# FP4 rounding constants in one bitwise pass, one table for exp and ln from the top, and new engine orders behind the middle

**Profile.** The page is one execution under the profiler, slowest core; times in us unless marked ns, Lnnn a source line. Parts: engine busy times, 40 slices in busy tenths (PEclk is TensorE's granted clock), DMA queues, the critical chain, the costliest instruction groups (busy, mean ns, idle before and its releaser), DMA issues.

```text
span 648.6 us, 8583 instructions
## 1 busy us (share of the span) xinstructions
PE 577.9 (89%) x2315; PEld 352.1 (54%) x2315; DVE 538.7 (83%) x1650; ACT 532.1 (82%) x1060; POOL 411.4 (63%) x468
## 2 busy tenths in 40 slices
PE   4679999999999999899999999999986897668764
PEld 2336656655655665555565666565544455356553
DVE  7595878778678778988878888789999999999993
ACT  3979898899889889989999976879888869966521
POOL 6344554643754654868655577787769796685582
PEclk9789999999999999999999999999997999879976
DMA  9200000000000010000000000000000000000002
GB/s 267 64 1 2 1 6 15 1 29 1 0 22 0 2 30 0 1 6 0 2 0 2 0 2 2 0 2 0 2 1 2 0 1 1 0 18 18 16 18 65
DMA packets 13103, 9.63 MB, mean 15 GB/s; under 512 B 960, under 2 KB 11648, under 8 KB 13056
## 3 DMA queue, kind: packets, MB, share of 16 engines
q1 hardware_dynamic: 13056, 9.09, 4.8%
HBM read 6.99 MB, written 2.10 MB: 14 GB/s over the span
## 4 chain that ended last, share of the span: by engine, by line
PE 44%; DVE 28%; ACT 15%; issue 6%; POOL 5%; DMA 1%; POOLq 0%; SPq 0%; DVEq 0%; ACTq 0%
PE bank L990 11%; PE bank L927 6%; PE bank L945 4%; PE bank L962 4%; DVE res L1270 3%; PE bank L955 3%; PE bank L979 3%; PE bank L981 3%; PE bank L980 3%; ACT L619 3%; PE bank L1086 2%; ACT rT L590 2%; PE bank L950 2%; DVE amax L1655 2%; DVE qx L1589 2%
## 5 line engine op out<-in xcount | busy, mean ns | idle before, releaser
L979 PE MATMUL bank<-x1h,w1h 128*128 128x512 f32 x128 | 84.8, 662 | 2.8 <-DVE x1l L1421 1.7
L333 POOL TENSOR_SCALAR ve<-mv 128x4 f32<-128x4 f32 x32 | 16.3, 508 | 96.8 <-DVE mv L1408 96.5
L990 PE MATMUL bank<-rT,iT 128*128 128x512 f32 x128 | 65.4, 592 | 0.0
L990 PE MATMUL bank<-hS,iT 128*128 128x512 f32 x128 | 65.4, 592 | 0.0
L1388 DVE BATCH_NORM_STATS2 st<-bank 128x6 f32<-128x128 f32 x128 | 28.4, 284 | 33.3 <-PE bank L927 33.3
L590 ACT ACTIVATE hS<-bank,vb_sb 128x512 f32<-128x512 f32 x64 | 43.9, 688 | 14.6 <-PE bank L981 14.4
L1149 PE MATMUL bank<-wguT,xT 128*128 128x352 f32 x128 | 44.8, 486 | 11.5 <-DVE rT L1648 9.4
L981 PE MATMUL bank<-x1h,w1l 128*128 128x512 f32 x128 | 50.4, 394 | 0.0
L980 PE MATMUL bank<-x1l,w1h 128*128 128x512 f32 x128 | 50.4, 394 | 0.0
L590 ACT ACTIVATE rT<-bank,vb_sb 128x512 f32<-128x512 f32 x64 | 44.1, 689 | 3.7 <-PE bank L981 3.6
L1149 PEld LDWEIGHTS bank<-wguT,xT 128*128 128x128 f32 x128 | 24.1, 201 | 27.9 <-issue 14.1
(11 more groups left out here) (272 smaller groups left out, 1870.9 us busy)
## 6 DMA issues: line engine op xcount, KB each, us to landing
res<-in_x SPq DMA_DIRECT2D x8, 256.0 KB, 5.2
iT<-in_w SPq DMA_DIRECT2D x8, 256.0 KB, 2.8
out_x<-res SPq DMA_DIRECT2D x8, 256.0 KB, 2.3
iT<-in_wa SPq DMA_DIRECT2D x4, 193.5 KB, 3.1
q_sb<-in_q SPq DMA_DIRECT2D x2, 256.0 KB, 4.4
s_sb<-in_s SPq DMA_DIRECT2D x2, 256.0 KB, 5.3
iT<-in_wo SPq DMA_DIRECT2D x4, 64.0 KB, 2.0
wgu_sb<-in_wgu SPq DMA_DIRECT2D x2, 128.0 KB, 4.6
```

What stands on the lines that cost most here:

```text
L979: pe.matmul(bank[c % 2][:], hi, x1h[n % 2][:], start=True, stop=False)
L990: mm = pe.matmul(bank[2][:], w2s[n // NB % 2][:, c * P:(c + 1) * P], hq4[c][:], start=(c == 0), stop=(c == K - 1))
```

**Starting point.**

| | before |
|---|---|
| median of 3 runs | 648.63 us (647.33 to 649.62) |
| the profiled execution's own time | 650.39 us |
| its span | 648.6 us |
| TensorE matmul busy | 577.9 us (89%) |
| VectorE busy | 538.7 us (83%) |
| ScalarE busy | 532.1 us (82%) |
| GpSimd busy | 411.4 us (63%) |
| TensorE busy from 40 to 440 us | 395.54 of 400 us |
| VectorE busy from 440 us to the end | 191.1 of 208.6 us |
| second pass of h on ScalarE, 128 x 1408, L844 | 1.47 us each, 6 times |
| second pass of h on VectorE, L1680 | 0.89 us each, 2 times |
| subtraction for x on VectorE, 128 x 512, L1625 | 0.68 us where not longer |
| rescaling of x on VectorE, L1634 | 0.68 us where not longer |
| subtraction for h on GpSimd, L498 | 3.17 and 3.39 us, 2 times each |
| rescaling of h on GpSimd, L505 | 2.67 us each, 4 times |
| statistics of an item on VectorE | 4 x 0.28 + 4 x 0.16 = 1.7 us |

**Reference program.**

```python
x = x + _layernorm(_L0_attn_ref(_layernorm(x), ...))   # 4 blocks of linear attention + MLP
x = x + _layernorm(_L0_ffn_ref(_layernorm(x), ...))    # int weights, silu MLP 128-512-128
x = x + _layernorm(_L1_attn_ref(_layernorm(x), ...))   # gated linear recurrence, a scan over 512 tokens
x = x + _layernorm(_L1_ffn_ref(_layernorm(x), ...))    # FP4 gate/up 128-352, silu, FP4 down

# in _L0_attn_ref, per block:
Q = elu(q) + 1; K = elu(k) + 1
KV = einsum('nsh,nsh->nh', K, v); Ksum = sum(K, axis=1)
Z = 1 / (Q * Ksum + 1e-6); V = Q * KV * Z

def fp4_quant_dequant(x):                    # GRID 0 .5 1 1.5 2 3 4 6
    xb = x.reshape(shape[:-1] + (shape[-1] // 16, 16))
    scale = max(max(abs(xb), axis=-1) / 6.0, 1e-12)
    xn = xb / scale
    idx = searchsorted(_MID, abs(xn))
    return GRID[idx] * sign(xn) * scale
```

**Patch.** For the FP4 constants, one pass with AND and then OR on the bits replaces the two passes. The lower limit of the constant, which was a max in the second pass, is taken inside the add and inside the subtract, which become three-operand instructions (scalar, two tensors). No constants for h are computed on ScalarE any more, and all subtractions are on VectorE; rescaling of x is on GpSimd but for item 0, and rescaling of h but for item 7. The weights take 9 steps in place of 10. The list of ScalarE begins with a load of the table that has exp and ln. From about step 20 of the first sublayer on, the lists of all engines and the PSUM bank numbers are new. The part of the diff that matters, with the long lists cut:

```diff
-MAGIC1, MAGIC0 = 0.71875 * 2 ** 22, 1.25 * 2 ** 22
+CLASS, MAGIC, LEAST = 0x40800000, 0x0B400000, 1.5 * 2 ** 22
...
-            copy_in(0); relu_q(0); exp_q(0); copy_in(1); relu_k(0); exp_k(0); relu_q(1); copy_in(2); exp_q(1)
-            relu_k(1); copy_in(3); exp_k(1); log_z(0); exp_z(0); log_z(1); exp_z(1); gelu_table(0); gelu_a(0)
+            exp_table(0); copy_in(0); relu_q(0); exp_q(0); copy_in(1); relu_k(0); exp_k(0); relu_q(1); copy_in(2)
+            exp_q(1); relu_k(1); copy_in(3); exp_k(1); log_z(0); exp_z(0); log_z(1); exp_z(1); gelu_table(0)
...
@@ ScalarE @@
-            def magic_h(n, **by):
-
-                p = n % 2
-                act.wait_ge(s["hand_done"], n + 1)
-                act.wait_ge(s["late_ready"], 3)
-                after(act, by)
-                act.activation(qm[p], qm[p], ACT.Identity, bias=magic0[:], scale=MAGIC1).then_inc(s["hm_done"], 1)
...
@@ def quant_weight(k): @@
                 elif k == 5:
-                    ins = dve.tensor_scalar(m.bitcast(I32), q.bitcast(I32), 0x7F800000, None, ALU.bitwise_and)
+                    ins = magic(m, q)
                 elif k == 6:
-                    ins = dve.tensor_scalar(m, m, 1.0, 1.5 * 2 ** 22, ALU.max, ALU.mult)
+                    ins = lift(q, m, q)
                 elif k == 7:
-                    ins = dve.tensor_tensor(q, q, m, ALU.add)
-                elif k == 8:
-                    ins = dve.tensor_tensor(q, q, m, ALU.subtract)
+                    ins = lower(q, m, q)
...
+            def lift(dst, m, x):
+
+                return dve.scalar_tensor_tensor(out=dst, in0=m, scalar=LEAST, in1=x, op0=ALU.max, op1=ALU.add)
+
+            def lower(dst, m, x):
+
+                return dve.scalar_tensor_tensor(out=dst, in0=m, scalar=LEAST, in1=x, op0=ALU.max, op1=ALU.subtract,
+                                                reverse1=True)
...
-            def exponent(m, x):
-
-                return dve.tensor_scalar(m.bitcast(I32), x.bitcast(I32), 0x7F800000, None, ALU.bitwise_and)
+            def magic(m, x):
+
+                return dve.tensor_scalar(m.bitcast(I32), x.bitcast(I32), CLASS, MAGIC, ALU.bitwise_and, ALU.bitwise_or)
...
             def magic_x(n):
                 p = n % 2
-                step(exponent(qmx[p], qxx[p][:]))
-                step(dve.tensor_scalar(qmx[p], qmx[p], 1.0, 1.5 * 2 ** 22, ALU.max, ALU.mult))
+                step(magic(qmx[p], qxx[p][:]))
...
             def round_x_(n):
                 p = n % 2
-                dve.tensor_tensor(qxx[p][:], qxx[p][:], qmx[p], ALU.add).then_inc(s["qx_done"], 1)
+                lift(qxx[p][:], qmx[p], qxx[p][:]).then_inc(s["qx_done"], 1)
...
-            def exponent_h(n):
+            def magic_h(n):
                 p = n % 2
                 dve.wait_ge(s["h_scaled"], n + 1)
                 if n == 1:
                     dve.wait_ge(s["wo_done"], STEPS)
-                exponent(qm[p], qx[p][:]).then_inc(s["hand_done"], 1)
...
-                dve.tensor_scalar(qm[p], qm[p], MAGIC1, MAGIC0, ALU.mult, ALU.add).then_inc(s["hm_done"], 1)
+                magic(qm[p], qx[p][:]).then_inc(s["hm_done"], 1)
...
@@ end of VectorE's list @@
-            scales_h(7); rescale_h(6); invert_h(7); divide_h(7); exponent_h(7); magic_h(7, hm_done=7); round_h(7)
-            lift_h(7, hs_done=7); rescale_h(7); add_o(4, res_whole=3); add_o(5, res_whole=6); add_o(6, res_whole=7)
-            add_o(7, res_whole=8)
+            gated(7, 3); peak_h(7); scales_h(7); invert_h(7); divide_h(7); magic_h(7); round_h(7); lift_h(7)
+            rescale_h(7, hq_done=7); add_o(2, res_whole=3); add_o(3, res_whole=4); add_o(4, res_whole=5)
+            add_o(5, res_whole=6); add_o(6, res_whole=7); add_o(7, res_whole=8)
```

More of the change, by code:

```diff
@@ L39 @@
 LAST = STEPS - NB
[L40 to L55, removed]
+B_A = (4, 4, 6, 7, 0, 1, 0, 3)
+B_H = (4, 7, 1, 4, 7, 7, 1, 6)
+B_F = ((4, 6, 4, 6), (4, 6, 2, 0), (2, 2, 1, 6), (2, 4, 1, 5), (6, 5, 7, 1), (0, 7, 3, 4), (5, 2, 5, 0), (6, 5, 0, 3))
+B_Z = (4, 0, 6, 1, 1, 6, 0, 3)
+B_Y = (4, 7, 6, 0, 1, 6, 2, 3)
+B_E = (2, 6, 6, 7, 5, 6, 2, 5)
+B_R = (2, 5, 6, 1, 2, 4, 2, 5)
+B_I = (4, 1, 0, 0, 7, 6, 0, 3)
+B_S = (7, 6, 1, 1, 6, 6, 4, 7)
+B_Q = (6, 1, 2, 4, 4, 3, 3, 2)
+B_G = ((6, 4, 5, 2), (1, 1, 4, 6), (7, 6, 7, 3), (4, 3, 7, 6), (3, 4, 4, 6), (3, 5, 3, 7), (3, 5, 3, 5), (2, 7, 7, 5))
+B_U = ((5, 2, 1, 0), (4, 6, 2, 7), (2, 0, 4, 7), (7, 2, 3, 5), (6, 1, 5, 7), (7, 6, 1, 5), (7, 1, 4, 7), (5, 4, 3, 6))
+B_T = ((0, 5, 1), (5, 6, 1), (5, 3, 0), (0, 2, 0), (6, 2, 6), (6, 2, 6), (6, 3, 6), (3, 4, 3))
+B_O = (1, 2, 0, 1, 7, 5, 6, 3)
+B_W = (6, 6, 7)
+B_V = 6
 def sandwich(nc, x, wa, wo, w1, w2, vb, wri, vecs, q1, q2, s1, s2, wgu, wd, out):
@@ L475, in center_x @@
                 affine(n, xc[n % 2], rs_3, "x_normed")
[L477 to L481, removed]
             def rescale_x(n, **by):
@@ L513, in _ @@
[L513 to L517, removed]
@@ new lines, in _ @@
+            ratio_h(0, SUM); inv2(29); ratio_h(1, SUM); gain_h(2, VAR); gain_h(3, VAR); sum2(30); inv_a(4, VAR)
+            ratio_h(2, VAR); inv2(30); ratio_h(3, VAR); sum2(31); inv_d(0, VAR); gain_h(4, SUM); inv_a(5, VAR)
+            inv_2(0, SUM); center_e(0); ratio_h(4, SUM); inv2(31); gain_h(5, SUM); inv_d(1, VAR); inv_a(6, VAR)
+            inv_2(1, VAR); center_e(1); center_h(5, hp_done=5); inv_d(2, VAR); inv_s(0, VAR); gain_h(6, SUM)
+            center_h(6); inv_2(2, SUM); center_e(2); inv_3(0, VAR); center_x(0); inv_a(7, VAR); inv_d(3, SUM)
@@ new lines, in _ @@
+            ratio_h(5, SUM); ratio_h(6, SUM); inv_2(3, SUM); center_e(3); gain_h(7, SUM); inv_s(1, VAR); center_h(7)
+            inv_d(4, SUM); inv_3(1, SUM); center_x(1); inv_2(4, SUM); inv_s(2, SUM); ratio_h(7, SUM)
+            rescale_x(1, xq_done=1); inv_d(5, SUM); inv_3(2, SUM); center_x(2); inv_2(5, VAR); rescale_h(0)
+            center_e(5, e_normed=5); inv_d(6, VAR); inv_s(3, SUM); rescale_x(2); inv_3(3, SUM); center_x(3)
+            restore_res(0); inv_2(6, SUM); center_e(6); inv_s(4, SUM); rescale_x(3); inv_d(7, SUM); rescale_h(1)
@@ new lines, in _ @@
+            inv_3(4, SUM); center_x(4); inv_s(5, SUM); inv_2(7, SUM); inv_o(0, SUM); inv_s(6, SUM); inv_3(5, SUM)
+            rescale_x(4); inv_3(6, SUM); rescale_h(2); inv_s(7, SUM); restore_res(1); rescale_x(5); inv_3(7, SUM)
+            inv_o(1, SUM); rescale_h(3); rescale_x(6); rescale_h(4); rescale_x(7); rescale_h(5); inv_o(2, SUM)
+            rescale_h(6); inv_o(3, SUM); inv_o(4, SUM); inv_o(5, SUM); restore_res(2); restore_res(3); restore_res(4)
+            restore_res(5); restore_res(6); inv_o(6, SUM); restore_res(7); inv_o(7, SUM)
@@ new lines, in _ @@
+            gelu_h(1, 2); gelu_f(0); gelu_h(1, 3); scale1(2); exp_table(0); exp_q(4); scale1(3); relu_k(4); exp_q(5)
+            exp_k(4); relu_k(5); exp_k(5); log_z(4); copy_in(7); exp_z(4); log_z(5); exp_z(5); gelu_table(0)
+            gelu_a(4); gelu_h(2, 0); gelu_b(4); gelu_f(1); gelu_a(5); gelu_h(2, 1); gelu_b(5); relu_q(6)
+            gelu_h(2, 2); relu_q(7); gelu_h(2, 3); scale2(0); gelu_h(3, 0); gelu_h(3, 1); gelu_f(2); gelu_h(3, 2)
+            scale1(4); gelu_h(3, 3); exp_table(0); exp_q(6); scale1(5); exp_q(7); relu_k(6); exp_k(6); relu_k(7)
@@ L681, in _ @@
+            scale2(1); exp_k(7); log_z(6); exp_z(6); log_z(7); exp_z(7); gelu_table(0); gelu_h(4, 0); gelu_a(6)
+            gelu_b(6); gelu_h(4, 1); gelu_f(3); gelu_a(7); gelu_b(7); gelu_h(4, 2); scale2(2); gelu_h(4, 3)
+            relu_q(8); relu_q(9); gelu_h(5, 0); gelu_h(5, 1); gelu_f(4); gelu_h(5, 2); scale1(6); gelu_h(5, 3)
+            exp_table(0); exp_q(8)
             for t in range(2, 8):
@@ new lines, in _ @@
+            gelu_h(22, 2); relu_q(27); gelu_h(22, 3); scale2(20); gelu_h(23, 0); gelu_h(23, 1); gelu_h(23, 2)
+            gelu_f(22); scale1(24); gelu_h(23, 3); exp_table(0); exp_q(26); scale1(25); relu_k(26); exp_q(27)
+            exp_k(26); relu_k(27); exp_k(27); log_z(26); exp_z(26); log_z(27); scale2(21); exp_z(27); gelu_table(0)
+            gelu_h(24, 0); gelu_a(26); gelu_f(23); gelu_b(26); gelu_h(24, 1); gelu_a(27); gelu_h(24, 2); gelu_b(27)
+            scale2(22); gelu_h(24, 3); gelu_h(25, 0); relu_q(28); gelu_h(25, 1); gelu_f(24); gelu_h(25, 2)
@@ new lines, in _ @@
+            gelu_h(30, 3); gelu_h(31, 0); scale2(28); gelu_h(31, 1); gelu_h(31, 2); gelu_f(30); silu_table()
+            silu_y(0, 0); silu_y(0, 1); silu_y(0, 2); scale_h(1); scale2(29); silu_y(0, 3); silu_y(1, 0)
+            center_h(2, hp_done=2); silu_y(1, 1); gelu_table(0); gelu_h(31, 3); copy_z(0); gelu_f(31); silu_table()
+            silu_y(1, 2); square1(4, sq1_done=4); silu_y(1, 3); silu_y(2, 0); scale2(30); square2(0); square1(5)
+            silu_y(2, 1); copy_e(0); center_h(4, hp_done=4); scale_h(3, hT_ready=3); silu_y(2, 2); tanh_r(0)
@@ new lines, in _ @@
+            root_r(3); silu_table(); silu_y(7, 0); silu_g(1, 0); silu_y(7, 1); tanh_i(4); tanh_r(4); silu_y(7, 2)
```

(106 more changed lines are left out.)

273 lines of the change are left out of this document (66 added, 207 removed).

**Effect.** The edit saved 2.5% of the run time.

| | before | after |
|---|---|---|
| median | 648.45 us (4 runs, 647.33 to 649.62) | 632.57 us (4 runs, 631.12 to 632.89) |
| ratio after / before | | 0.975, 95% interval 0.9727 to 0.9774 |
| span of the profiled execution | 648.6 us | 630.8 us |
| VectorE busy | 538.7 us | 526.5 us |
| span less VectorE busy | 109.9 us | 104.3 us |

The change gained 15.9 us where 7.5 were forecast.

The account below looks back on a forecast made before the run. The prediction took a ScalarE chain to bound the start, TensorE to be nearly full from 40 to 440 us, and VectorE to set the pace afterwards. Savings of 5.1 + 1 + 1.5 = about 7.5 us gave 641.0 us, range 636.0 to 645.5.

Parts of the forecast that it names:

- Table loads, 5.1 us: At the start, four activation-table loads on the chain through ScalarE all go, taking 5.1 us off and moving everything behind it.
- VectorE's work even: From about 440 us, VectorE's removed work (about 12 us) and added work (about 12.6 us) roughly cancel.
- VectorE stood idle or stretched for some 20 us; I count 1.5 us more from that: After 440 us, the new order fills gaps in VectorE's some 20 us of idle or stretched time, saving 1.5 us.
- One pass less on the last chain, 1 us: On the final chain, the last block's magic takes one pass, not two in sequence, saving 1 us or more.
- The way to the other side: After 440 us, new lists and banks leave VectorE waiting 8 to 10 us longer: 652 us; slower by over 0.3%: 0.04.

**Why the forecast had the direction and missed the size.**

The forecast was 641 us (636 to 645.5), from three terms: the four table loads (5.1 us), one pass less on the last item's chain (1 us), and fewer gaps and less stretching on VectorE (1.5 us), with VectorE's own work even. The time was 632.57 us.

**Main cause.** VectorE sets the time of the last third, before and after. The new kernel gives it about the same work, but before the change 23 of its instructions after 440 us were stretched by 16.5 us in all while GpSimd ran passes over two tensors, and after it 6 by 5.7 us. Stretched means over 0.3 us longer than the shortest of the same line and shape. These 10.8 us are most of the 12.2 us that VectorE's busy time lost (538.7 to 526.5), and of the 17.8 us between the profiled executions. That such passes hold VectorE up, and that it reaches the end of the kernel, was shown by leaving eight of them out of the old kernel (its output then lacks the mean): VectorE's list was the same, its stretch fell by 4.5 us and the time by 4.5 us. The rest of the 17.8 us is 5.6 us less waiting on VectorE, about 4.1 of it from the table, and some 1.4 us that these two leave.

- **Table loads, 5.1 us: right on their chain, somewhat too large for the kernel.** VectorE reached its next layer norm 5.1 us earlier. Two short instructions there were then held up by GpSimd passes (the eight took 4.21 us in place of 2.13), and the first MLP started 3.5 us earlier. With the table load alone the old kernel had no such stretch there, started the first MLP 4.8 us earlier and gained 2.6 to 5.3 us.
- **VectorE's work even: right.** Counted were 12.0 us removed and 12.6 added. The traces show 12.2 us less busy, of which 10.8 is stretch, which leaves 1.4 us. One price in the count already held stretch: the rescalings of h that leave VectorE were taken at their mean of 1.8 us, where an undisturbed one took 1.63 us. The add and subtract with a maximum inside cost 1.62 us, and AND with OR 0.89 us, as assumed.
- **"VectorE stood idle or stretched for some 20 us; I count 1.5 us more from that": the step that failed.** The mechanism was named, but its room was seen too small and its size was a guess. After 440 us VectorE was idle for 17.5 us and stretched by 16.5, 34 us in all, and stretch alone fell by 10.8 us. The signs were in the profile of before: the division of h had a mean of 1928 ns where the shortest took 1.61 us, and eight subtractions on GpSimd, which go away, took two tensors each. But these explain a part only. With the rounding change and the subtractions on VectorE in the old order the stretch was still 14.4 us and the time the same as before (ratio 1.0013); with the rescalings moved too it was 12.8 us, and the kernel 0.5% slower. In the new order it is 5.7 us, and 6.6 with the old two passes put back. So the larger part is the new order's: GpSimd's large passes lay beside VectorE instructions with two tensors from SBUF for 30.0 us before, 24.1 us with the rounding change in the old order, and 8.8 us after.
- **One pass less on the last chain, 1 us: too small.** From the last maximum over h to the end it was 30.3 us before and 25.1 after. The second pass is 0.9 us of this, four stretched instructions 2.8 us, and the rescaling of item 6, now on GpSimd, 1.6 us. The last two stand in the sums of VectorE already.
- **The way to the other side, new lists that leave VectorE waiting, did not come in the new order, but was real**: with the parts of the change put into the old order by hand VectorE waited 7.8 us longer than with the table alone, and the kernel took 652.1 us.

These runs do not give each part a worth of its own, as they also moved work. One pass in place of two gave nothing in the old order, where eight subtractions came to VectorE along with it. In the new one it was worth 11.8 us, with all sixteen second passes on VectorE. The new order with two passes was at 644.4 us, no better than the old one with the table load (645.3 us): what it saved in stretch paid for the work brought to VectorE. Not separated is how much of the order's effect is the order of the lists and how much the new PSUM banks, and no run had the new order with the old kernel's division of work among the engines.

**What to carry to other kernels.**

Where VectorE sets the pace, compare the mean of each of its groups with the shortest instruction of the same shape: here the excess was time under GpSimd's passes, and in the run without eight of them it came off the time in full. GpSimd's passes did no harm beside instructions that read PSUM or take a maximum; beside an AND of one tensor they did. GpSimd's idle time is therefore no licence to hand it work with two tensors. And cost a shorter instruction, the work that moves along with it and a new order together: here the first alone, with its subtractions, and the last alone, with all second passes on VectorE, were each worth under 1 us beyond the table load, and both together 12 to 13 us (645.3 to 632.6 us).

**What the runs showed of the hardware.**

- VectorE and GpSimd hold each other up for whole instructions, whichever starts second: a division of 1.61 us took 2.42, a scan of 1.21 us 2.05, an AND of 0.42 us 2.81 (beside a GpSimd rescaling of 2.94 us), and a GpSimd product of 1.04 us 2.42. The amount is, within 0.2 us, what remained of the other's instruction. A maximum of one tensor (1.60 us) and an add from a PSUM bank (four in 1.12 us) beside a GpSimd pass of 2.59 us were not longer.
- The collisions are repeatable: in all five profiled kernels with the old order one and the same scan, between 502 and 508 us, took 1.93 or 1.94 us in place of 1.21.
- A max with a scalar inside an add or a subtract of two tensors (1.62 us at 128 x 1408) cost no more than the plain one (1.62 us), and two bit operations no more than one (0.89 us).
